# Row maxima in three batches per projection chunk over a four-bank ring, and a cross-attention loop that goes unit by unit

### Which function is being tuned?

```python
qh = (q @ Wq.T + bq).reshape(B, Nq, H, D).transpose(0, 2, 1, 3)
kh = (k @ Wk.T + bk).reshape(B, Nkv, H, D).transpose(0, 2, 1, 3)
vh = (v @ Wv.T + bv).reshape(B, Nkv, H, D).transpose(0, 2, 1, 3)
attn = jax.nn.softmax(jnp.einsum('bhqd,bhkd->bhqk', qh, kh) * D ** -0.5, axis=-1)
out = jnp.einsum('bhqk,bhkd->bhqd', attn, vh)
```

### What was edited?

In a projection chunk the jobs, before in up to twelve places (after each product), go into three: behind each half of the key product and in the middle of the value products. There the banks form a ring of four. In cross-attention the pair is given up: each unit has its jobs (the same number per unit, over three banks), then the scores of the unit after the next, then one value product. The output rows of a group are copied by ScalarE after unit 0 of the next group, before after unit 1. The core of the diff:

```diff
...
-        head_bank = score_b[:, 0:2, :].rearrange("p a n -> p (a n)")
+        head_banks = side[0:2] + [score_b[:, 2 * i:2 * i + 2, :].rearrange("p a n -> p (a n)") for i in range(2)]
...
-        PAIRS = UNITS // 2
-        STEPS = 2 * (PAIRS * (NG - 1) - 3)
+        JOB_UNITS = UNITS * (NG - 1) - 6
+        HEAD_JOBS = HEAD_MAX + 2
+        HEAD_PLACES = 3
...
+            first, count = HEAD_MAX * a // chunks, HEAD_MAX * b // chunks - HEAD_MAX * a // chunks
+            return range(first + count * place // HEAD_PLACES, first + count * (place + 1) // HEAD_PLACES)
...
-        def job_bank(job, m):
-
-            return head_bank if job % 3 == 2 and m < HEAD_MAX else side[job % 3]
+        def job_bank(job):
+
+            return head_banks[job % 4] if job < HEAD_JOBS else side[(job - HEAD_JOBS) % 3]
+
+        def job_before(job):
+
+            return job - 3 if job < HEAD_JOBS else job - 2 if job >= HEAD_JOBS + 3 else 0
...
-                a, b = head_range(n)
-                lots = [a, min(a + 4, b), min(a + 6, b), min(a + 8, b), b]
-                jobs[0] = max_jobs(jobs[0], range(lots[step], lots[step + 1]))
+                for place in ((0, 1), (2,), (), ())[step]:
+                    jobs[0] = max_jobs(jobs[0], head_jobs_at(n, place))
...
-                        head_jobs(h * KT + k)
+                    head_jobs(h)
...
-                        head_jobs(KT * KT + j * KT + k)
+                    if j == CT // 2 - 1:
+                        head_jobs(2)
...
-                for pair in range(PAIRS):
-                    for h in range(2):
-                        u = 2 * pair + 2 + h
-                        if u < UNITS:
-                            unit_scores(i, u)
-                        elif i + 1 < NG:
-                            unit_scores(i + 1, u - UNITS)
...
-                        step = 2 * (i * PAIRS + pair) + h
-                        job = max_jobs(job, body_range(step))
...
-                    for u in range(2 * pair, 2 * pair + 2):
-                        unit_values(i, i * UNITS + u, u)
+                for u in range(UNITS):
+                    n = i * UNITS + u
...
+                    job = max_jobs(job, body_jobs_at(n))
...
+                    if u + 2 < UNITS:
+                        unit_scores(i, u + 2)
+                    elif i + 1 < NG:
+                        unit_scores(i + 1, u + 2 - UNITS)
...
+                    unit_values(i, n, u)
```

More of the change, by code:

```diff
@@ L188, in cross_attention, with head_jobs_at @@
         SHIFT_LAG = 8
-        PAIRS = UNITS // 2
-        STEPS = 2 * (PAIRS * (NG - 1) - 3)
-        def head_range(n):
+        JOB_UNITS = UNITS * (NG - 1) - 6
+        HEAD_JOBS = HEAD_MAX + 2
+        HEAD_PLACES = 3
+        def head_jobs_at(n, place):
             chunks = NCHUNK - 1 - HEAD_CHUNK
@@ L196, in head_range, with body_jobs_at @@
             b = max(0, min(chunks, n - HEAD_CHUNK + 1))
-            return HEAD_MAX * a // chunks, HEAD_MAX * b // chunks
-        def body_range(step):
+            first, count = HEAD_MAX * a // chunks, HEAD_MAX * b // chunks - HEAD_MAX * a // chunks
+            return range(first + count * place // HEAD_PLACES, first + count * (place + 1) // HEAD_PLACES)
+        def body_jobs_at(unit):
             n = MAX_JOBS - HEAD_MAX
-            return range(HEAD_MAX + n * min(step, STEPS) // STEPS, HEAD_MAX + n * min(step + 1, STEPS) // STEPS)
+            return range(HEAD_MAX + n * min(unit, JOB_UNITS) // JOB_UNITS, HEAD_MAX + n * min(unit + 1, JOB_UNITS) // JOB_UNITS)
         def shift_due(m):
             return m // GJOBS - 1 if m >= GJOBS and m % GJOBS == SHIFT_LAG - 1 else None
-        def job_bank(job, m):
-            return head_bank if job % 3 == 2 and m < HEAD_MAX else side[job % 3]
+        def job_bank(job):
+            return head_banks[job % 4] if job < HEAD_JOBS else side[(job - HEAD_JOBS) % 3]
+        def job_before(job):
+            return job - 3 if job < HEAD_JOBS else job - 2 if job >= HEAD_JOBS + 3 else 0
         def of_job(m):
@@ L380, in probabilities @@
                                    scores[u % 2], ACT.Exp).then_inc(s_ex, 1)
-                    if u == 1 and not first:
+                    if u == 0 and not first:
                         copy_output(i - 1)
@@ L424, in max_job @@
                 dve.wait_ge(s_job, job + 1)
-                v.reduce_max(maxes[:, k, c:c + 1], job_bank(job, m), AXX).then_inc(s_jd, 1)
+                v.reduce_max(maxes[:, k, c:c + 1], job_bank(job), AXX).then_inc(s_jd, 1)
             def make_shift(job):
@@ L433, in make_shift, with shift_job @@
                                        op0=ALU.mult, op1=ALU.subtract).then_inc(s_sh, 1)
-            def shift_job(job, m, i, r):
+            def shift_job(job, i, r):
                 row = HROWS * r + 2 * D
@@ L439, in shift_job @@
                 v.tensor_copy(qst[i % QBUFS][1][row:row + 2, :, :].rearrange("p h n -> p (h n)"),
-                              job_bank(job, m)[row:row + 2, :]).then_inc(s_jd, 1)
+                              job_bank(job)[row:row + 2, :]).then_inc(s_jd, 1)
             def max_jobs(job, some):
@@ L450, in max_jobs @@
                         for r in range(2):
-                            shift_job(job, m, shift_due(m), r)
+                            shift_job(job, shift_due(m), r)
                             job += 1
@@ L514, in _ @@
             for i in range(NG):
-                for pair in range(PAIRS):
-                    for h in range(2):
-                        if pair == 1 and h == 0 and i > 0:
-                            out_job(job, side[job % 3], i - 1)
-                            job += 1
-                        step = 2 * (i * PAIRS + pair) + h
-                        job = max_jobs(job, body_range(step))
[L522 to L526, removed]
+                for u in range(UNITS):
+                    n = i * UNITS + u
+                    if u == 1 and i > 0:
+                        out_job(job, job_bank(job), i - 1)
+                        job += 1
+                    job = max_jobs(job, body_jobs_at(n))
+                    if n == JOB_UNITS + 2:
+                        for r in range(2):
+                            shift_job(job, NG - 1, r)
+                            job += 1
+            out_job(job, job_bank(job), NG - 1)
             dve.wait_ge(s_ot, 1)
@@ L552, in max_job, with shift_job, shift_jobs @@
                     pe.wait_ge(s_kq_first[i][q] if i < 2 else s_kq[i % 2][q], 16 * KEY_LOADS * max(1, i // 2))
-                if job >= 3:
-                    pe.wait_ge(s_jd, job - 2)
-                pe.matmul(job_bank(job, m), qst[i % QBUFS][0][own, slot, half * P:(half + 1) * P],
+                wait_past(pe, s_jd, job_before(job))
+                pe.matmul(job_bank(job), qst[i % QBUFS][0][own, slot, half * P:(half + 1) * P],
                           kst[i % 2][0][own, slot, c * CHUNK:(c + 1) * CHUNK], start=True, stop=True).then_inc(s_job, 1)
-            def shift_job(job, m, r):
+            def shift_job(job, r):
                 row = HROWS * r + 2 * D
-                pe.wait_ge(s_jd, job - 2)
+                wait_past(pe, s_jd, job_before(job))
                 for a in range(4):
-                    mm = pe.matmul(job_bank(job, m)[row:row + 2, a * P:(a + 1) * P], shift[:, 2 * a + r, :],
+                    mm = pe.matmul(job_bank(job)[row:row + 2, a * P:(a + 1) * P], shift[:, 2 * a + r, :],
                                    identb[:, :], start=True, stop=True)
                 mm.then_inc(s_job, 1)
-            def shift_jobs(job, m, i):
+            def shift_jobs(job, i):
                 pe.wait_ge(s_sh, i + 1)
                 for r in range(2):
-                    shift_job(job, m, r)
+                    shift_job(job, r)
                     job += 1
@@ L582, in max_jobs @@
                     if shift_due(m) is not None:
-                        job = shift_jobs(job, m, shift_due(m))
+                        job = shift_jobs(job, shift_due(m))
                 return job
@@ L589, in project @@
                 s = n % CTX_BUFS
-                first, last = head_range(n)
-                places = 3 * KT * CT // 2
                 def head_jobs(place):
-                    count = last - first
-                    jobs[0] = max_jobs(jobs[0], range(first + count * place // places, first + count * (place + 1) // places))
+                    jobs[0] = max_jobs(jobs[0], head_jobs_at(n, place))
                 pe.wait_ge(s_ctx[s], 16 * (n // CTX_BUFS + 1))
@@ L684, in _ @@
             for i in range(NG):
-                for pair in range(PAIRS):
-                    for h in range(2):
-                        u = 2 * pair + 2 + h
-                        if u < UNITS:
-                            unit_scores(i, u)
-                        elif i + 1 < NG:
-                            unit_scores(i + 1, u - UNITS)
[L692 to L699, removed]
+                for u in range(UNITS):
```

(17 more changed lines are left out.)

### What did one profiled run look like?

One profiled execution on the slowest core, in us unless ns is written; L12 is line 12 of the kernel. 1 busy time (PEld: TensorE's weight loads), 2 busy tenths in 40 slices (PEclk: granted clock), 3 DMA queues, 4 the chain that ended last, 5 costly groups with the idle time before them and its releaser, 6 DMA issues. The chain is left out here.

```text
span 785.0 us, 15760 instructions
## 1 busy us (share of the span) xinstructions
PE 699.8 (89%) x6372; PEld 393.6 (50%) x6372; DVE 479.4 (61%) x816; ACT 386.4 (49%) x540; POOL 75.3 (10%) x129
## 2 busy tenths in 40 slices
PE   7969999998999999999999999999698786289993
PEld 4634333344444444444444444454456554289993
DVE  4737787784888888888888888810462576210001
ACT  3322322225666666666666667689126662123221
POOL 2181091000000000000000000000240000200001
PEclk9988999998999999999999999999899999579997
DMA  7692588425323333423423421000295000275412
GB/s 220 177 250 82 161 211 202 113 62 148 82 62 72 82 72 62 85 63 68 92 64 69 82 56 28 2 2 3 83 342 149 1 2 2 91 278 176 154 53 68
DMA packets 55172, 79.86 MB, mean 102 GB/s; under 512 B 8441, under 2 KB 38649, under 8 KB 55097
## 3 DMA queue, kind: packets, MB, share of 16 engines
q1 hardware_dynamic: 50880, 70.04, 33.4%
q0 software_dynamic: 4224, 8.85, 4.8%
HBM read 61.57 MB, written 17.30 MB: 100 GB/s over the span
## 5 line engine op out<-in xcount | busy, mean ns | idle before, releaser
L425 DVE TENSOR_REDUCE wq<-bank 128x1 f32<-128x512 f32 x480 | 302.7, 684 | 75.4 <-PE bank L556 74.7
L379 ACT ACTIVATE probs<-score_a 128x1024 f32<-128x1024 f32 x128 | 131.1, 1024 | 104.7 <-PE score_a L664 103.5
L672 PE MATMUL bank<-probs,values 128*17 128x256 f32 x2048 | 136.6, 384 | 0.2 <-ACT probs L379 0.2
L379 ACT ACTIVATE probs<-score_b 128x1024 f32<-128x1024 f32 x128 | 130.3, 1018 | 3.6 <-PE score_b L664 2.9
L556 PE MATMUL bank<-kst,qst 64*128 64x512 bf16 x352 | 109.8, 386 | 15.7 <-DMA kst<-k_parts 6.3
L672 PEld LDWEIGHTS bank<-probs,values 128*17 128x17 f32 x2048 | 47.7, 97 | 55.8 <-ACT probs L379 17.8
L615 PE MATMUL score_a<-wv,probs 128*128 128x256 f32 x256 | 75.3, 412 | 0.0
L604 PE MATMUL bank<-probs,wk 128*128 128x512 f32 x128 | 67.6, 647 | 5.6 <-DMA bk<-in_L_xattn_bk 5.6
L556 PEld LDWEIGHTS bank<-kst,qst 64*128 64x128 bf16 x352 | 27.3, 94 | 74.5 <-DVE wq L425 47.2
L664 PE MATMUL score_a<-qst,kst 64*128 64x256 bf16 (+1 forms) x768 | 60.1, 275 | 3.2 <-ACT probs L379 2.0
L664 PE MATMUL score_b<-qst,kst 34*128 34x256 bf16 (+1 forms) x768 | 60.5, 271 | 0.4
(11 more groups left out here) (199 smaller groups left out, 721.8 us busy)
## 6 DMA issues: line engine op xcount, KB each, us to landing
w<-in_L_ffn_W SPq DMA_DIRECT2D x19, 1024.0 KB, 6.3
k_parts<-parts SPq DMA_DIRECT2D x32, 384.0 KB, 4.9
kst<-k_parts SPq DMA_DIRECT2D x48, 192.0 KB, 3.3
probs<-in_ctx SPq DMA_DIRECT2D x16, 512.0 KB, 4.9
kst<-k_parts SPq DMA_DIRECT2D x48, 128.0 KB, 3.9
kst<-k_parts POOLq DMA_DIRECT2D x16, 192.0 KB, 5.3
kst<-k_parts SPq DMA_DIRECT2D x48, 64.0 KB, 3.6
kst<-k_parts POOLq DMA_DIRECT2D x16, 128.0 KB, 6.4
```

The costliest lines, as they stand in the source:

```text
L379: act.activation(probs[r][:].rearrange("p h n -> p (h n)"), scores[u % 2], ACT.Exp).then_inc(s_ex, 1)
L425: v.reduce_max(maxes[:, k, c:c + 1], job_bank(job, m), AXX).then_inc(s_jd, 1)
L672: mm = pe.matmul(acc[32 * j:32 * j + D + 1, :], values[:, i // GROUPS * UNITS + u, i % GROUPS * HG + j, :], probs[u % len(probs)][:, j, :] ...
```

### What were the times without the change?

| | us |
|---|---|
| median of three runs | 790.16 (789.86 to 792.99) |
| the profiled execution, its time | 786.81 |
| the profiled execution, its span | 785.0 |
| busy TensorE / VectorE / ScalarE | 699.8 / 479.4 / 386.4 |
| row maxima on VectorE, 480 of them | 302.7, 684 ns each |
| exponentials on ScalarE, 256 | 261.4 |

### What happened to the run time?

New time over old: 0.9491, so faster.

The changed kernel takes 750.22 us (median of four runs, 748.85 to 752.39) against 791.16 for the kernel before (four runs, 789.86 to 792.99): ratio 0.9491, 95% interval 0.9457 to 0.9525. The profiled execution took 749.92 us.

The account below looks back on a forecast made before the run. In cross-attention no engine was taken as truly full (TensorE 95%, VectorE 85% busy); their coupling through three side banks held it back. 790 less 24 and 4 gave 762, said as 765 for waits at unit heads; range 750 to 784.

Parts of the forecast that it names:

- Cross-attention: 24 us forecast: Cross-attention: even spacing, two jobs per unit, saves 0.11 us on each of 218 units with jobs, 24 us gained.
- The length of a unit: Cross-attention: 1.41 us before, from 71 exponentials in 100 us; about 1.30 after, with VectorE estimated at 1.27.
- TensorE's part of 1.21: Cross-attention: TensorE needs near 1.21 us per unit, half of 2.42, plus 0.07 for one more turn.
- The last 38 units: End of cross-attention: these units are bound by the exponentials and stay as they were.
- Projection: 4 us forecast: Projection: six or seven fewer turns in ten chunks could give 13 us; counted as 4 since VectorE nearly fills a chunk.
- The size of a turn: Projection: turning between shapes is perhaps 0.2 of the 0.63 us that a value pair and a job take.
- the sum: Whole kernel: 790 less 24 and 4, or 762 us; said as 765 for waits at the head of units.
- The strongest way to end slower: Cross-attention: TensorE is the real limit; two more turns per pair cost 28 us, about 815; slower by over 0.5%: 0.06.

### Why the prediction found both causes and sized only one

The forecast was 765 us in a range from 750 to 784; 750.22 lies at its lower edge. Two causes of about equal weight made the kernel faster: evenly spaced jobs no longer wait for maxima in cross-attention (21.0 us), and in the projection TensorE turns three times per chunk between float32 products and jobs, before up to ten times (20.6 us). The forecast had named both and sized one of them.

*Cross-attention: 24 us forecast, 21.0 measured.* The reason given was that TensorE and VectorE are coupled through three side banks: jobs came in bursts of up to four per pair of units, so the last waited for a maximum, and VectorE ran dry later. This was right. With each maximum cut to half its columns in the kernel before, TensorE's work unchanged, the time from the first to the last exponential fell from 361.1 to 335.0 us: 26.1 us hung on the maxima. The same cut in the changed kernel brought 2.0 (340.1 to 338.1). The unit loop alone, with the old projection, took 341.5 us there. Going unit by unit spaces the jobs evenly; whether they stand ahead of the scores or behind them matters little (343.6 us with the scores first, and 749.01 in all). The small move of the output rows' copy came with the unit loop in every run and was not tried by itself.

*The length of a unit: 1.41 us before and 1.30 after forecast, 1.48 and 1.37 measured.* The 24 us were 0.11 us on each of 218 units. The 1.41 came from 71 instructions of ScalarE in 100 us, read as exponentials; only 68 exponentials start there, and two of the others copy output rows. The 1.30 leaned on TensorE's part of 1.21, from two value products 2.42 us apart, read as a pair without a stall. Only three jobs stood between those two; with each maximum cut to half a pair with four took 2.66 us, 1.33 a unit. Both lengths were too low by the same 0.07, so that the difference came near is in part luck. The last 38 units, which were to stay as they were, took 41.8 us in place of 40.0.

*Projection: 4 us forecast, 20.6 measured.* This is the step that was mis-sized. It named the right cause, TensorE's turns between the float32 products and the bf16 jobs, and 13 us for them, and then struck most of it off because "VectorE's maxima and splits nearly fill a chunk already". They did not hold the chunk up: in the three chunks of before that were read VectorE was busy for 9.4 to 9.8 us of about 12, and with each maximum cut to half, 7.7 us busy, the chunk was 12.1 us still. They do nearly fill the new chunk (9.03 us of 9.1), and with the same cut, 6.4 us busy, it was 9.1 us all the same. The size of a turn was also low, about 0.2 us against 0.3. The forecast took the 0.63 us between 158.01 and 158.64 for a value pair and a job. That is only the value pair and the way to the job; the next value product starts at 158.95, so the two take 0.94:

```profile
158.95 1.13 PE L615 MATMUL score_a<-wv,probs 128*128 128x256 f32 x4
```

A lone job, 0.22 us of work, lengthened the chunk by 0.53. A batch of three or four lengthens it by 0.74, since jobs in a batch also run two at a time. Ten lone jobs so cost 5.3 us and three batches 2.2. With the jobs back in twelve places but over four banks the chunks stayed at 12 us (765.73 and 769.75 us in all); three batches with three banks gave 757.79. So it is the batches that pay, and the fourth bank pays 4.7 us on top by the first exponential, since a batch of four waits otherwise.

*What the sum left out.* Shorter chunks gave less time to the stores of the key parts. ScalarE waited 6.9 us for one of them, and two chunks took 12.7 and 14.4 us instead of 9.1: 8.9 us of the projection's gain went back, most of it in that wait. Nine chunks at 2.9 us are 26; with 3.3 from the first chunk that has jobs (21.5 to 18.2), less 8.9, that is the 20.6 measured.

*The strongest way to end slower* was that two more turns of TensorE per pair would cost 28 us. Their price shows with each maximum cut to half in both loops: 338.1 us unit by unit, 335.0 by pairs, so 3.1 us, and 2.2 of them in the last 38 units, which have no jobs.

*What stays open.* After the last exponential the profiled execution of the change took 4.8 us longer (242.2 against 237.4). In the 50 us that begin 51.5 us after the last exponential the granted clock was 0.83, and 0.97 before. Nothing there is touched by the change. The kernel before with each maximum cut to half showed the same 0.83 and took 243.4 us there, while the changed kernel with the scores first took 238.1 at 0.93, so it does not go with the change. Why it varies was not tried.

### What carries over to other kernels?

In this kernel small products of another shape that are put between large ones, to fill time, cost the turn each time: count a lone one by the distance between the starts of its neighbours, not by its own length, and put as many in one place as there are banks to hold them. Where one engine fills a small ring for another, an even flow is worth more than an order that is a little cheaper for the first engine by itself. Before striking off an expected gain because another engine is "nearly full", read that engine's busy time in the stage, and look at what a shorter stage does to its transfers. Before dividing a window by a number of instructions, check that they are all of one kind; and read a cycle from one start to the next start of the same work, so that the way there and the way back are both in it.

### What did the runs show of the hardware?

Going from 128-row float32 products to 64-row bf16 ones and back costs TensorE about 0.3 us at a granted clock of 1.00, which is 2.4 GHz: a lone job lengthens the stream by 0.53 us (0.21 ahead of it, 0.32 to the next product), and a pair of jobs followed by other 64-row bf16 work takes 0.22 (307.93 to 308.15). The Trainium skill ("TensorEngine Tiling (Array Packing)", Key Properties) says that changing the tiling mode, not just the tile, drains TensorE. The 0.3 us fit that, but the number type changes with the rows here, so these traces do not tell which of the two costs it. Two jobs on the two halves of the rows run side by side: in a batch of four the second two start 0.23 us after the first two (89.74 and 89.97), and the next float32 product follows 0.30 later, the same as behind a last single job (85.06 to 85.36).
